# Graph attention over 8192 nodes: the opening's loads, the first gates and the order of first-band work rearranged

## The chip, the cores and the metric

The kernel runs on one core of a Trainium2 chip. Times are device microseconds of that core for one execution; runs of this kernel before the change spread from 975.62 to 975.95. The profile is one separate execution of the same program.

## What is computed

`x` is 8192 x 128 float32, `adj` 8192 x 8192 int32 of zeros and ones (256 MB, by far the largest input), `W` 128 x 128, `a` 256 x 1. Cut to what matters:

```python
h  = maximum(layernorm(x), 0)
Wh = h @ W
s1, s2 = Wh @ a[:128], Wh @ a[128:]
e  = leaky_relu(s1[:, None] + s2[None, :], 0.2)
att = softmax(where(adj > 0, e, -9e15), axis=1)
out = x + elu(att @ Wh)
```

## The kernel before

**Bands, chunks, units.** The 8192 output rows are 8 bands of 1024. For each band the 8192 columns are 8 chunks of 1024, and each chunk is 8 steps (`v` or `u`) of 128 columns. A band's chunk of `adj` (4 MB) is loaded as two units (2 MB each, `UNITS` = 16 for a band), and a unit as four DMAs of 512 KB by `load_unit` (L193, its DMA at L199): groups 0 and 1 by SyncE's queue (SP), 2 and 3 by ScalarE's (ACT). `raw` has four unit slots.

**The way of one unit.** ScalarE turns the integers into bytes, `form_gates` (L453, L458), into one of two `gate` slots, and counts `gate_ready`. VectorE transposes them, `turn_unit` (L743, L745; called by `turn_ahead`, L831), and counts `turned_ready`. For each step VectorE makes `weights = max(rbc, beta) * gate` (`weigh`, L767, 1024 wide), into one of four slots, and TensorE multiplies them with `wh` (`multiply`, L1074, L1078: 8 float32 matmuls, 16 entries in the trace). Exponentials are factored: `beta` and a factor of `wh` come from s2 (`source_factors`, L425), `rbc` from s1 (`exp_rows`, L467).

**The first band** does all this while the rows of `x` are still being prepared. Chunk n of `x` (`load_x`, L188, four DMAs of 128 KB) goes through `statistics(n, part)` on VectorE (L636), then for n = 0, 1 through `variances` and `deviations`, and for n >= 2 through `late_variances(n)` on GpSimd (L317): it adds up, signals `late_ready`, waits for `seeds(n)` of VectorE (L663: a first guess of the inverse square root), makes three Newton steps and signals `norm_ready`. Then follow `normalise` (GpSimd for n <= 2 except its first half, ScalarE from n = 3, L410), transposes on TensorE (`turn(2n)`, `turn(2n+1)`, L1030, L1040), `relu` on ScalarE (L416, L420), `products` on TensorE (L1044, L1050), `source_factors` on ScalarE, `take_products` on VectorE (L697), which counts `wh_ready`. `turn_z(1)` (L1058) and `exp_rows(1)` are for the second band.

**The first chunk** is special: `first_chunk` weighs the first 512 rows of all 8 steps (`weigh_half`, L753, multiplied by `multiply_half(v, 0, ...)`, L1097, L1101), then the other 512 (`weigh_other_half`, L761). Below, w'4 is the fifth step of this second half.

**Order.** Each engine works in the order in which the code is written, and a wait stops all that stands behind it on that engine. ScalarE also issues its half of the loads: `load_ahead(u)` (L499) issues unit u+2. From chunk 2 on, and in the bands after the first, the change leaves the order as it is (its `load_ahead` aside).

Of the kernel before, what the change touches and what calls it, by code (L numbers as in the profile page):

```python
# [13 lines left out]
P = 128  # L14
# [6 lines left out]
QUAD = 4  # L21
# [17 lines left out]
def graph_attention(nc, x, adj, w, a, out):  # L39
# [15 lines left out]
    ROWS_BEHIND = {0: 3, 2: 4, 4: 5, 6: 6, 8: 7}  # L55
# [6 lines left out]
    with ExitStack() as ctx:  # L62
# [20 lines left out]

# [11 lines left out]
        a21 = sb("a21", [P, 2])  # L95
        stats = sb("stats", [P, NT, 6])
# [35 lines left out]
        def product_banks(g):  # L132
# [4 lines left out]
        raw_in = [sem(f"raw_in{k}") for k in range(RAW_SLOTS)]  # L137
        r_stored, r_in = sem("r_stored"), sem("r_in")
# [4 lines left out]
        wt_turned, wt_ready, wa_done, wa_ready = (  # L143
            sem("wt_turned"), sem("wt_ready"), sem("wa_done"), sem("wa_ready"))
# [10 lines left out]
        first_gates, first_half = sem("first_gates"), sem("first_half")  # L155
# [45 lines left out]

        def store_band(eng, band, groups, signal):
# [12 lines left out]
        def _(sp):  # L215
# [9 lines left out]
            for k in range(1, EARLY + 1):  # L225
                for group in (0, 1):
                    load_x(sp, k, group)
            for u in range(RAW_SLOTS):
# [38 lines left out]
            def general_path():  # L267
                for k in range(EARLY + 1 + RAW_SLOTS // 2, CHUNKS):
                    load_rows(k, range(4))
                for k in range(RAW_SLOTS):  # L270
                    sp.wait_ge(raw_in[k], 64)
# [127 lines left out]
        def _(act):  # L399
            for k in range(EARLY + 1):  # L400
                for group in (2, 3):
                    load_x(act, k, group)
            load_unit(act, 0, 0, (2, 3))
# [36 lines left out]
            deviations(0)  # L440
            act.wait_ge(norms_done, 1)
            nc.scalar.activation(bound[:, :], ps[:, 1, 0:2], ACT.Sqrt, scale=float(F)).then_inc(bound_ready, 1)
            normalise(0, 0)
            for group in (2, 3):
                load_x(act, 3, group)
            load_unit(act, 0, 1, (2, 3))
            deviations(1)
            relu(0)
            relu(1)
            load_unit(act, 0, 2, (2, 3))  # L450

            def safe_path():
                def form_gates(band, u):  # L453
                    turn = u // RAW_SLOTS + 1
                    act.wait_ge(raw_in[u % RAW_SLOTS], band * (UNITS // RAW_SLOTS * 64) + turn * 64)
# [36 lines left out]
                def first_words():  # L492
                    act.wait_ge(raw_in[0], 64)
                    nc.scalar.activation(gate[:, 0, :, 0:P], raw[:, 0, :, 0:P], ACT.Sign).then_inc(first_gates, 1)  # L494
                    act.wait_ge(first_gates, 1)
                    act.wait_ge(first_half, 1)
                    act.sem_inc(gate_ready, 1)

# [13 lines left out]
                def first_band():  # L512
                    source_factors(0)
                    source_factors(1)
                    first_words()
                    load_rows(2)
# [3 lines left out]
                    load_ahead(1)  # L520
                    for u in range(1, UNITS):
                        form_gates(0, u)
                        if 2 <= u < UNITS - 1:
# [6 lines left out]
                        if u == 2:  # L530
                            relu(5)
                        if u == 3:
# [60 lines left out]
            def general_path():  # L593
                load_unit(act, 0, 3, (2, 3))
# [33 lines left out]
        def _(dve):  # L628
# [40 lines left out]
            dve.wait_ge(wt_turned, 1)  # L669
            nc.vector.tensor_copy(wt[:, :], ps[:, 4, 0:P]).then_inc(wt_ready, 1)  # L670
            for part in range(2):
                statistics(0, part)
            variances(0)
            dve.wait_ge(wa_done, 1)
            link(nc.vector.tensor_copy(wext[:, F:FE], ps[:, 5, 0:2]))
# [5 lines left out]
            deviations(0)  # L681
            for part in range(2):
                statistics(1, part)
# [6 lines left out]
            deviations(1)  # L690
            for part in range(2):
# [4 lines left out]
            def safe_path():  # L696
# [49 lines left out]

                def second_words():
                    dve.wait_ge(raw_in[0], 64)
                    words = slice(P, 2 * P)
                    nc.vector.tensor_scalar(gate[:, 0, :, words], raw[:, 0, :, words], 0, None, ALU.is_gt)\  # L750
                        .then_inc(first_half, 1)
# [83 lines left out]
                def first_chunk():  # L835
                    dve.wait_ge(r_ready, 1)
                    dve.wait_ge(turned_ready, 1)
                    for v in range(STEPS):
                        weigh_half(v)
                        if v == 1:  # L840
                            statistics(3, 0)
                        if v == 3:
                            statistics(3, 1)
                    turn_ahead(1)
                    dve.wait_ge(turned_ready, 2)
                    for v in range(STEPS):
                        weigh_other_half(v)
                        if v == 1:
# [72 lines left out]
                second_words()  # L921
# [3 lines left out]
                take_products(1)  # L925
                seeds(EARLY)
                dve.wait_ge(first_gates, 1)
                dve.wait_ge(first_half, 1)
# [91 lines left out]
        def _(pe):  # L1020
            pe.wait_ge(consts, 4)
            pe.wait_ge(w_in, 16)
            nc.tensor.transpose(ps[:, 4, 0:P], wext[:, 0:F], identf[:, :]).then_inc(wt_turned, 1)
            pe.wait_ge(wt_ready, 1)
            pe.wait_ge(a_in, 32)
# [227 lines left out]
```

## Time and profile before

| | us |
|---|---|
| median of 3 runs | 975.79 |
| lowest, highest | 975.62, 975.95 |
| the profiled execution | 976.71 |
| its span in the profile | 975.0 |

The span begins with the first instruction and ends with the last; what lies around it is 1.7 us. Times of rows are counted from its start. PE is TensorE, PEld its weight loads, DVE VectorE, ACT ScalarE, POOL GpSimd; SPq and ACTq are the sequencers that issue DMAs. TensorE's rows count a float32 matmul as two entries and a transpose as one. PEclk is the granted share of TensorE's clock, 1.00 being 2.4 GHz and 0.50 being 1.2 GHz.

### The profile page before, as it was taken

How to read it: one execution, taken by the hardware profiler on the slowest of the kernel's cores; microseconds unless marked ns; L12 is line 12 of the kernel's file. 1: busy time of each engine (PE TensorE's matmuls, PEld its weight loads, DVE VectorE, ACT ScalarE, POOL GpSimd, SP SyncE). 2: the span in 40 equal slices, each digit the busy share in tenths (PEclk: the TensorE clock that was granted, in tenths of full speed). 3: DMA queues.
4: the chain of work that ended last, by engine and by line, in shares of the span. 5: the costliest groups of instructions: out<-in, count | busy, mean ns of one | idle time of the engine just before them, and what ended most of it. 6: DMA issues, size and time to landing. Idle time of an engine off the chain costs nothing.

```text
span 975.0 us, 20816 instructions
## 1 busy us (share of the span) xinstructions
PE 950.0 (97%) x8427; PEld 946.0 (97%) x8427; DVE 858.7 (88%) x912; ACT 521.6 (54%) x309; POOL 61.2 (6%) x140
## 2 busy tenths in 40 slices
PE   4899999999999999999999999999999999999996
PEld 3899999999999999999999999999999999999995
DVE  5899889899888988899888998889888998889985
ACT  4678754655455545455445554555554654465520
POOL 3755200000000000000000000000000000000000
PEclk9999999999999999999999999999999999999998
DMA  9999999999999999999999999999999999999700
GB/s 269 306 344 338 326 249 295 338 289 357 313 297 295 301 327 299 299 284 324 315 293 291 277 354 293 295 290 296 330 310 290 290 317 303 276 308 289 226 0 25
DMA packets 276947, 280.75 MB, mean 288 GB/s; under 512 B 9696, under 2 KB 272032, under 8 KB 276896
## 3 DMA queue, kind: packets, MB, share of 16 engines
q1 hardware_dynamic: 140176, 143.48, 53.2%
q10 hardware_dynamic: 136720, 136.63, 50.8%
q8 instruction: 27, 0.44, 0.2%
q14 instruction: 24, 0.20, 0.1%
HBM read 275.84 MB, written 4.23 MB: 287 GB/s over the span
## 4 chain that ended last, share of the span: by engine, by line
PE 91%; DMA 6%; DVE 1%; ACT 1%; SPq 0%; issue 0%; ACTq 0%
PE ps L1078 90%; DMA raw<-in_adj 6%; PE ps L1050 1%; PE ps L1040 0%; SPq L190 0%; ACT big L420 0%; ACT gate L494 0%; DVE big L904 0%; ACT gate L458 0%; DVE big L915 0%; DVE obuf L918 0%; SPq L224 0%; SPq L199 0%; DVE big L912 0%; ACTq L190 0%
## 5 line engine op out<-in xcount | busy, mean ns | idle before, releaser
L1078 PE MATMUL ps<-wh,weights 128*128 (+1 forms) x8064 | 904.0, 275 | 1.1 <-DVE weights L769 1.1
L1078 PEld LDWEIGHTS ps<-wh,weights 128*128 128x128 f32 x8064 | 902.3, 192 | 1.4 <-issue 1.2
L769 DVE SCALAR_TENSOR_TENSOR weights<-big,beta 128x1024 f32<-128x1024 f32 x504 | 632.9, 1275 | 88.9 <-PE ps L1078 87.6
L458 ACT ACTIVATE gate<-raw 128x4096 uint8<-128x4096 int32 x127 | 459.7, 3620 | 358.8 <-DVE big L745 321.3
L745 DVE STREAM_TRANSPOSE big<-gate 128x1024 int32<-128x1024 int32 x128 | 158.5, 1238 | 1.9 <-ACT gate L458 1.8
L485 ACT ACTIVATE big<-ps,rden 128x128 f32<-128x128 f32 x56 | 15.2, 383 | 13.0 <-issue 13.0
L1101 PE MATMUL ps<-wh,weights 128*128 128x129 f32 x128 | 17.9, 297 | 1.6 <-ACT big L420 0.8
L585 ACT ACTIVATE big<-big 128x512 f32<-128x512 f32 x2 | 1.3, 630 | 33.9 <-DVE big L904 33.9
L1101 PEld LDWEIGHTS ps<-wh,weights 128*128 128x128 f32 x128 | 16.6, 209 | 2.6 <-DVE weights L763 1.4
L1050 PE MATMUL ps<-wext,big 128*128 128x130 f32 x128 | 16.9, 286 | 0.4 <-issue 0.4
L1050 PEld LDWEIGHTS ps<-wext,big 128*128 128x128 f32 x128 | 16.1, 202 | 0.8 <-issue 0.8
L811 DVE SCALAR_TENSOR_TENSOR big<-mean_wh,empty,big 128x128 f32<-128x128 f32 x56 | 15.3, 347 | 0.2
L640 DVE BATCH_NORM_STATS2 stats<-xs 128x6 f32<-128x128 f32 x64 | 13.6, 279 | 1.6 <-DMA xs<-in_x 1.2
L490 ACT ACTIVATE big<-big 128x1024 f32<-128x1024 f32 x7 | 7.4, 1058 | 10.2 <-issue 10.2
L420 ACT ACTIVATE big<-ps 128x512 f32<-128x512 f32 x16 | 9.5, 593 | 4.8 <-PE ps L1040 4.5
L702 DVE TENSOR_TENSOR wh<-ps,wh 128x512 f32<-128x512 f32 x16 | 10.8, 676 | 0.3 <-ACT beta L432 0.2
L431 ACT ACTIVATE wh<-ps,bias 128x4 f32<-128x4 f32 x16 | 4.2, 262 | 12.4 <-PE ps L1050 12.4
L412 ACT ACTIVATE obuf<-xs,shift,scale 128x128 f32<-128x128 f32 x24 | 9.5, 484 | 0.0
L822 DVE TENSOR_TENSOR big<-big 128x1024 f32<-128x1024 f32 x7 | 8.5, 1220 | 0.0
L827 DVE TENSOR_TENSOR obuf<-big,xs 128x1024 f32<-128x1024 f32 x7 | 8.3, 1184 | 0.0
L412 ACT ACTIVATE big<-xs,shift,scale 128x128 f32<-128x128 f32 x20 | 8.0, 483 | 0.0
L333 POOL TENSOR_TENSOR root<-root,late_var 128x8 f32<-128x8 f32 x18 | 7.7, 427 | 1.4
(101 smaller groups left out, 143.5 us busy)
## 6 DMA issues: line engine op xcount, KB each, us to landing
raw<-in_adj ACTq DMA_DIRECT2D x256, 512.0 KB, 10.8
raw<-in_adj SPq DMA_DIRECT2D x256, 512.0 KB, 11.7
out_x<-obuf SPq DMA_DIRECT2D x28, 128.0 KB, 9.1
big<-r_rows SPq DMA_DIRECT2D x6, 512.0 KB, 16.3
xs<-in_x ACTq DMA_DIRECT2D x16, 128.0 KB, 10.2
xs<-in_x SPq DMA_DIRECT2D x16, 128.0 KB, 9.6
out_x<-obuf SPq DMA_DIRECT2D x4, 64.0 KB, 1.7
out_x<-obuf ACTq DMA_DIRECT2D x4, 64.0 KB, 2.0
```

Of the source, the lines that this page charges most:

```text
L412: ins = nc.scalar.activation(xn[n % 2][:, odd * GROUP + u, :], xs[:, t, :], ACT.Identity, bias=shift[:, t:t + 1], scale=scale[:, t:t + 1])
L420: nc.scalar.activation(ht[:, g % 2, :], ps[:, xt_bank(g), :], ACT.Relu, scale=NORM, accum_out=hsum[:, g:g + 1]).then_inc(ht_ready, 1)
L458: nc.scalar.activation(gate[:, u % GATE_SLOTS, :, :], raw[:, u % RAW_SLOTS, :, :], ACT.Sign)\
L485: ins = nc.scalar.activation(hbuf[:, rows], columns, ACT.Copy, scale=by)
L640: ins = nc.vector.bn_stats(stats[:, t, :], xs[:, t, :])
L702: nc.vector.tensor_tensor(to[:, :, :, 0:F], source[:, :, :, 0:F], to[:, :, :, F:FD].to_broadcast([P, 2, 2, F]), ALU.mult)
L745: return nc.vector.transpose(turned[:, chunk, :, half * UNIT:(half + 1) * UNIT], words)
L769: nc.vector.scalar_tensor_tensor(weights[:, v % WT_SLOTS, :], rbc[:, half, :], beta[:, bass.ds(jt, 1)], turned_bytes[:, chunk, v // QUAD, ...
L811: ins = nc.vector.scalar_tensor_tensor(hbuf[:, rows], mean_wh[:, :], empty[:, t // BANK_TILES, t % BANK_TILES:t % BANK_TILES + 1], hbuf[:, ...
L1050: ins = nc.tensor.matmul(product_banks(g)[:, u // 2, u % 2 * FE:(u % 2 + 1) * FE], ht[:, g % 2, u * P:(u + 1) * P], wext[:, :], start=True ...
L1078: ins = nc.tensor.matmul(acc[half][:, t // BANK_TILES, t % BANK_TILES, 0:FD], weights[:, u % WT_SLOTS, t * P:(t + 1) * P], moving, start=s ...
L1101: ins = nc.tensor.matmul(acc[0][:, t // BANK_TILES, t % BANK_TILES, 0:FD], weights[:, v % WT_SLOTS, t * P:(t + 1) * P], wh[:, v, 0:FD], st ...
```

## The change

1. Loads. Both queues now load, in the same order: x chunk 0, half of W, x chunk 1, unit 0 (in 16 pieces of 128 KB, `load_first_unit`, counted by `unit0_in`), then x chunk 2. `a` comes as one row of 256 numbers rather than as two columns; TensorE turns it with two small matmuls. ScalarE issues the last two pieces of unit 0 after `deviations(0)`, unit 1's group 2 after `relu(1)`, its group 3 after `source_factors(1)`, and unit 2 after `relu(3)`. `load_ahead` starts at u = 1. SyncE loads all four groups of x chunk 3.
2. Unit 0's gates are both made by VectorE (`gate_words(0)` ahead of `statistics(2)` and the branch on `flag`, `gate_words(1)` behind `take_products(0)`). Before, ScalarE made one half (L494) and VectorE the other (L750).
3. ScalarE runs a tiny Exp ahead of its branch, so that the load of the exp table stands there.
4. `warm`, small matmuls whose result is not used: 5 after `wa`, 4 in place of 16 later.
5. The order of the first chunks on VectorE, TensorE and ScalarE.

```diff
@@ loads
-            sp.dma_start(wext[:, 0:F], w).then_inc(w_in, 16)
-            for group in (0, 1):
-                load_x(sp, 0, group)
-            for k in range(2):
-                sp.dma_start(a21[:, 1 - k:2 - k], a[k * F:(k + 1) * F, :]).then_inc(a_in, 16)
...
+            load_rows(0, (0, 1))
+            load_w(sp, 0)
+            load_rows(1, (0, 1))
+            sp.dma_start(a_row, a.rearrange("f o -> o f")).then_inc(a_in, 16)
+            load_first_unit(sp, 0, range(QUAD))
+            load_first_unit(sp, 1, range(QUAD))
+            load_rows(2, (0, 1))
+            load_rows(3, range(4))
...
+        def load_first_unit(eng, group, parts):
+            for b in parts:
+                rows = adj_runs[0][:, b, 0, :, group * RUN:(group + 1) * RUN]
+                eng.dma_start(raw[group * SQ:(group + 1) * SQ, 0, b * 4:(b + 1) * 4, :], rows).then_inc(unit0_in, 16)
@@ ScalarE, first band
-                    first_words()
-                    load_rows(2)
+                    load_unit(act, 0, 1, (3,))
                     exp_rows(0)
                     relu(2)
                     relu(3)
-                    load_ahead(1)
+                    load_unit(act, 0, 2, (2, 3))
+                    load_rows(2)
+                    act.wait_ge(word_gates, 2)
+                    act.sem_inc(gate_ready, 1)
                     for u in range(1, UNITS):
                         form_gates(0, u)
-                        if 2 <= u < UNITS - 1:
+                        if u < UNITS - 1:
                             load_ahead(u)
...
-                        if u == 2:
+                        if u == 3:
                             relu(5)
-                        if u == 3:
                             source_factors(4)
@@ VectorE
+            def gate_words(part):
+                dve.wait_ge(unit0_in, UNIT0_PIECES * 16)
+                words = slice(part * P, (part + 1) * P)
+                nc.vector.tensor_scalar(gate[:, 0, :, words], raw[:, 0, :, words], 0, None, ALU.is_gt)\
+                    .then_inc(word_gates, 1)
...
                         weigh_half(v)
                         if v == 1:
-                            statistics(3, 0)
-                        if v == 3:
-                            statistics(3, 1)
+                            take_products(1)
+                        if v == 2:
+                            seeds(EARLY)
+                        if v in (4, 6):
+                            statistics(3, v // 2 - 2)
...
                         weigh_other_half(v)
-                        if v == 1:
+                        if v == STEPS - 1:
                             seeds(3)
...
-                            if c == 1 and v in (1, 2):
-                                take_products(v + 3)
+                            if c == 1 and v in (2, 3):
+                                take_products(v + 2)
...
-                            if c + 3 < CHUNKS and v == (0 if c == 1 else 1):
+                            if c + 3 < CHUNKS and v == (6 if c == 1 else 1):
                                 seeds(c + 3)
@@ TensorE
-                        if v == 6:
-                            turn(4)
                         multiply_half(v, 0, half_ready, half_used)
                     for v in range(STEPS):
-                        if v == 1:
+                        if v == 4:
+                            turn(4)
+                        if v == 7:
                             turn(5)
-                        if v == 6:
-                            products(4)
-                            products(5)
                         multiply_half(v, 1, weights_ready, weights_used)
...
+                            if (c, u) == (1, 0):
+                                products(4)
+                                products(5)
-                            if u == 1 and n < CHUNKS:
+                            if u == (3 if c == 1 else 1) and n < CHUNKS:
                                 turn(2 * n)
-                            if u == 5 and n < CHUNKS:
+                            if u == (6 if c == 1 else 5) and n < CHUNKS:
                                 turn(2 * n + 1)
-                            if (c, u) == (1, 3):
+                            if (c, u) == (1, 4):
                                 pe.wait_ge(wh_ready, 6)
                                 turn_z(1)
```

TensorE in the first chunk (8 matmuls are one step; L1101 before is L1131 after, `turn` is L1040 and L1070, `products` L1050 and L1080). Before:

```order
L1101 MATMUL ps<-wh,weights 128x129 x8
L1040 MATMUL ps<-identf,big 128x128 x4
L1101 MATMUL ps<-wh,weights 128x129 x12
L1040 MATMUL ps<-identf,big 128x128 x4
L1101 MATMUL ps<-wh,weights 128x129 x20
L1050 MATMUL ps<-wext,big 128x130 x8
L1101 MATMUL ps<-wh,weights 128x129 x8
L1078 MATMUL ps<-wh,weights 128x129 x8
```

After:

```order
L1131 MATMUL ps<-wh,weights 128x129 x32
L1070 MATMUL ps<-identf,big 128x128 x4
L1131 MATMUL ps<-wh,weights 128x129 x12
L1070 MATMUL ps<-identf,big 128x128 x4
L1131 MATMUL ps<-wh,weights 128x129 x4
L1080 MATMUL ps<-wext,big 128x130 x8
L1108 MATMUL ps<-wh,weights 128x129 x24
```

`turn(4)`, the first four transposes, has moved from behind the sixth half step to behind the twelfth, `turn(5)` to behind the fifteenth, and `products(4)` and `products(5)` behind all sixteen.

VectorE from the middle of the first chunk's second half to chunk 1 (`seed` is `seeds`, STREAM_TRANSPOSE `turn_unit`; L763 and L783 are half steps, L769 and L789 whole ones). Before:

```order
L763 SCALAR_TENSOR_TENSOR weights<-big,beta 128x512
L745 STREAM_TRANSPOSE big<-gate 128x2x512
L763 SCALAR_TENSOR_TENSOR weights<-big,beta 128x512
L640 BN_STATS stats<-xs 128x6 x4
L763 SCALAR_TENSOR_TENSOR weights<-big,beta 128x512
L745 STREAM_TRANSPOSE big<-gate 128x2x512
L769 SCALAR_TENSOR_TENSOR weights<-big,beta 128x1024
L666 TENSOR_SCALAR seed<-late_var 128x8
L667 TENSOR_SCALAR seed<-seed 128x8
```

After:

```order
L783 SCALAR_TENSOR_TENSOR weights<-big,beta 128x512
L771 STREAM_TRANSPOSE big<-gate 128x2x512
L783 SCALAR_TENSOR_TENSOR weights<-big,beta 128x512
L657 BN_STATS stats<-xs 128x6 x4
L783 SCALAR_TENSOR_TENSOR weights<-big,beta 128x512
L683 TENSOR_SCALAR seed<-late_var 128x8
L684 TENSOR_SCALAR seed<-seed 128x8
L771 STREAM_TRANSPOSE big<-gate 128x2x512
L789 SCALAR_TENSOR_TENSOR weights<-big,beta 128x1024 x3
```

`seeds(3)`, which stood behind the second half step (w'1), now stands behind the last, w'7, and so behind the transpose of unit 2's gates; `seeds(4)`, which stood behind chunk 1's first step, stands behind its seventh (not in these rows).

## Rows read from the trace of the kernel before

**Rows 1.** The page: busy us of each engine, its share of the span, instructions.

```profile
PE 950.0 (97%) x8427; PEld 946.0 (97%) x8427; DVE 858.7 (88%) x912; ACT 521.6 (54%) x309; POOL 61.2 (6%) x140
```

**Rows 2.** Timeline of PE: start, us, engine, line, out<-in, entries, idle before.

```profile
25.15 3.78 PE L1101 MATMUL ps<-wh,weights 128*128 128x129 f32 x16 [0.85 <-ACT big L420]
...
37.82 3.19 PE L1101 MATMUL ps<-wh,weights 128*128 128x129 f32 x24
...
55.43 3.87 PE L1078 MATMUL ps<-wh,weights 128*128 128x129 f32 x32
...
69.00 7.31 PE L1078 MATMUL ps<-wh,weights 128*128 128x129 f32 x64
```

**Rows 3.** DMA issues of unit 0 by narrow windows: engine, KB, us from issue to landing.

```profile
raw<-in_adj ACTq DMA_DIRECT2D x1, 512.0 KB, 10.2
```

**Rows 4.** Chain of waits that ended last, opening: start, us, what.

```profile
6.11 13.74 DMA raw<-in_adj
```

**Rows 5.** Stretches: us, busy by engine (x), PEclk, DMA share, GB/s.

```profile
0.00:10.00 10.00, 1.59 (x5) 1.18 (x5) 3.82 (x23) 1.83 (x4) 1.89 (x10) 1.00 0.78 208
10.00:20.00 10.00, 7.42 (x40) 5.70 (x40) 4.56 (x27) 5.09 (x15) 6.73 (x12) 1.00 1.10 298
24.00:28.00 4.00, 3.15 (x15) 2.88 (x14) 3.88 (x11) 2.02 (x5) 3.34 (x9) 0.50 1.10 347
38.00:42.00 4.00, 3.49 (x29) 3.11 (x29) 3.96 (x12) 1.67 (x3) 3.27 (x10) 1.00 1.13 200
```

**Rows 6.** Timeline of ACT, its queue and DVE, up to the first half steps.

```profile
14.05 2.31 ACTq L199 DMA_DIRECT2D raw<-in_adj  x1
...
17.56 1.28 ACT L431 ACT_TABLE_LOAD   x1 [3.44 <-issue]
19.87 1.23 DVE L750 TENSOR_SCALAR gate<-raw 128x2048 uint8<-128x2048 int32 x1 [5.12 <-DMA raw<-in_adj]
22.89 1.25 DVE L745 STREAM_TRANSPOSE big<-gate 128x1024 int32<-128x1024 int32 x1
24.26 1.41 DVE L757 SCALAR_TENSOR_TENSOR weights<-big,beta 128x512 f32<-128x512 f32 x2
```

**Rows 7.** Timeline of ACT: a relu and the gates of units 2, 4.

```profile
34.90 0.60 ACT L420 ACTIVATE big<-ps 128x512 f32<-128x512 f32 x1 [1.80 <-PE ps L1040]
35.49 3.61 ACT L458 ACTIVATE gate<-raw 128x4096 uint8<-128x4096 int32 x1
46.44 3.19 ACT L412 ACTIVATE obuf<-xs,shift,scale 128x128 f32<-128x128 f32 x8
51.13 3.62 ACT L458 ACTIVATE gate<-raw 128x4096 uint8<-128x4096 int32 x1 [1.51 <-DMA raw<-in_adj]
```

**Rows 8.** Timeline of DVE, first chunk's end and chunk 1.

```profile
37.64 0.17 DVE L667 TENSOR_SCALAR seed<-seed 128x8 int32<-128x8 int32 x1
42.74 1.24 DVE L745 STREAM_TRANSPOSE big<-gate 128x1024 int32<-128x1024 int32 x1
44.53 0.86 DVE L640 BATCH_NORM_STATS2 stats<-xs 128x6 f32<-128x128 f32 x4
45.31 0.73 DVE L763 SCALAR_TENSOR_TENSOR weights<-big,beta 128x512 f32<-128x512 f32 x1
48.66 0.17 DVE L667 TENSOR_SCALAR seed<-seed 128x8 int32<-128x8 int32 x1
49.94 0.69 DVE L702 TENSOR_TENSOR wh<-ps,wh 128x512 f32<-128x512 f32 x1
55.95 1.25 DVE L769 SCALAR_TENSOR_TENSOR weights<-big,beta 128x1024 f32<-128x1024 f32 x1
```

**Rows 9.** Timeline of POOL: ends of two Newton chains, and pieces between.

```profile
43.53 0.23 POOL L337 TENSOR_SCALAR shift<-root 128x8 f32<-128x8 f32 x1
...
50.72 1.22 POOL L335 TENSOR_TENSOR scale<-seed,root 128x8 f32<-128x8 f32 x1
...
55.68 0.23 POOL L337 TENSOR_SCALAR shift<-root 128x8 f32<-128x8 f32 x1
```

More of the change, by code:

```diff
@@ L82, in graph_attention @@
         s2_all = big
+        a_row = weights[0:1, 0, 0:2 * F]
         xn = [hbuf.rearrange("p (t f) -> p t f", f=F), obuf[:, :].rearrange("p (t f) -> p t f", f=F)]
@@ L95, in graph_attention @@
         a21 = sb("a21", [P, 2])
+        spare = sb("spare", [P, 1])
         stats = sb("stats", [P, NT, 6])
@@ L269, in general_path @@
                     load_rows(k, range(4))
-                for k in range(RAW_SLOTS):
+                sp.wait_ge(unit0_in, UNIT0_PIECES * 16)
+                for k in range(1, RAW_SLOTS):
                     sp.wait_ge(raw_in[k], 64)
@@ L399, in _ @@
         def _(act):
[L400 to L403, printed above, removed]
+            for group in (2, 3):
+                load_x(act, 0, group)
+            load_w(act, 1)
+            for group in (2, 3):
+                load_x(act, 1, group)
+            load_first_unit(act, 2, range(QUAD))
+            load_first_unit(act, 3, (0, 1))
             def normalise(n, odd):
@@ L440, in _ @@
             deviations(0)
+            load_first_unit(act, 3, (2, 3))
+            normalise(0, 0)
+            for group in (2, 3):
+                load_x(act, 2, group)
             act.wait_ge(norms_done, 1)
             nc.scalar.activation(bound[:, :], ps[:, 1, 0:2], ACT.Sqrt, scale=float(F)).then_inc(bound_ready, 1)
[L443 to L446, printed above, removed]
+            relu(0)
             deviations(1)
-            relu(0)
             relu(1)
-            load_unit(act, 0, 2, (2, 3))
+            load_unit(act, 0, 1, (2,))
+            act.wait_ge(consts, 4)
+            nc.scalar.activation(spare[:, :], ones[:, 0:1], ACT.Exp)
             def safe_path():
                 def form_gates(band, u):
-                    turn = u // RAW_SLOTS + 1
-                    act.wait_ge(raw_in[u % RAW_SLOTS], band * (UNITS // RAW_SLOTS * 64) + turn * 64)
+                    act.wait_ge(raw_in[u % RAW_SLOTS], landed(band, u))
                     if not isinstance(band, int) or band * UNITS + u >= GATE_SLOTS:
@@ L593, in general_path @@
             def general_path():
-                load_unit(act, 0, 3, (2, 3))
+                load_unit(act, 0, 1, (3,))
+                for u in range(2, RAW_SLOTS):
+                    load_unit(act, 0, u, (2, 3))
                 for group in (2, 3):
@@ L673, in _ @@
             variances(0)
+            dve.wait_ge(wt_turned, 1)
+            nc.vector.tensor_copy(wt[:, :], ps[:, 4, 0:P]).then_inc(wt_ready, 1)
+            dve.wait_ge(a_turned, 1)
+            nc.vector.tensor_copy(a21[:, :], ps[:, 5, 0:2]).then_inc(wt_ready, 1)
+            deviations(0)
+            statistics(1, 0)
             dve.wait_ge(wa_done, 1)
-            link(nc.vector.tensor_copy(wext[:, F:FE], ps[:, 5, 0:2]))
+            link(nc.vector.tensor_copy(wext[:, F:FE], ps[:, 6, 0:2]))
             dve.sem_inc(wa_ready, 1)
@@ L680, in _ @@
             nc.vector.scalar_tensor_tensor(squares[:, 1:2], v, 0.0, v, ALU.min, ALU.mult).then_inc(squares_ready, 1)
-            deviations(0)
-            for part in range(2):
-                statistics(1, part)
+            statistics(1, 1)
             variances(1)
@@ L690, in _ @@
             deviations(1)
+            gate_words(0)
             for part in range(2):
@@ L924, in safe_path @@
                 take_products(0)
[L925 to L928, printed above, removed]
+                gate_words(1)
+                dve.wait_ge(word_gates, 2)
                 turn_unit(0, 0, 0).then_inc(turned_ready, 1)
@@ L1020, in _, with warm @@
         def _(pe):
+            def warm(count):
+                for k in range(count):
+                    nc.tensor.matmul(ps[:, 2, 0:BANK_TILES * FE], tiny[:, :],
+                                     mean_rows[:, :, :].rearrange("p t f -> p (t f)"), start=True, stop=True)
             pe.wait_ge(consts, 4)
-            pe.wait_ge(w_in, 16)
+            pe.wait_ge(w_in, 32)
             nc.tensor.transpose(ps[:, 4, 0:P], wext[:, 0:F], identf[:, :]).then_inc(wt_turned, 1)
-            pe.wait_ge(wt_ready, 1)
-            pe.wait_ge(a_in, 32)
-            nc.tensor.matmul(ps[:, 5, 0:2], wt[:, :], a21[:, :], start=True, stop=True).then_inc(wa_done, 1)
+            pe.wait_ge(a_in, 16)
+            for k in range(2):
+                ins = nc.tensor.matmul(ps[:, 5, 1 - k:2 - k], a_row[:, k * F:(k + 1) * F], ones[0:1, 0:1],
+                                       start=True, stop=True)
+            ins.then_inc(a_turned, 1)
+            pe.wait_ge(wt_ready, 2)
+            nc.tensor.matmul(ps[:, 6, 0:2], wt[:, :], a21[:, :], start=True, stop=True).then_inc(wa_done, 1)
+            warm(5)
             pe.wait_ge(squares_ready, 1)
@@ L1160, in band_of_products @@
                     chunk_of_products(band, CHUNKS - 1, half, stop=True)
-                def warm(count):
-                    for k in range(count):
-                        nc.tensor.matmul(ps[:, 2, 0:BANK_TILES * FE], tiny[:, :],
-                                         mean_rows[:, :, :].rearrange("p t f -> p (t f)"), start=True, stop=True)
                 products(0)
                 products(1)
-                warm(16)
+                warm(4)
                 turn_z(0)
```

39 lines of the change are left out of this document (16 added, 23 removed).

## The prediction

> **What bounds the kernel now.** I read the page first: TensorE is busy for 950.0 of 975.0 us [rows 1], so a change can only move the rest, and nearly all of that lies in the opening. Then the timeline of TensorE. The first real multiplication starts at 25.15 and the fourth step's multiplications of chunk 1 at 55.43; at 69.00 a row holds 64 entries, four steps, and 64 more start every 7.15 us (0.112 us an entry) [rows 2]. A step of 16 entries is thus 1.79 us. From the start of chunk 1 on TensorE hardly waits. What counts for the end is therefore by how much a given step deep in the first band comes earlier or later. I take chunk 2's fifth step, c2u4: today at 69.00 + 3 x 1.79 = 74.4.
>
> Then the stretches: the clock is at half (1.2 GHz) in 24 to 28 us [rows 5], since TensorE had stood before, and the first 120 entries take 41.01 - 25.15 = 15.9 us [rows 2] where 13.4 would do. The chain that ended last shows what holds the start: unit 0, whose DMA issued at 6.11 took 13.74 us [rows 4], so its gates start at 19.87 [rows 6].
>
> **Part 1, loads: unit 0 lands about 4 us earlier.** ScalarE's last share of unit 0, issued at 4.4, took 10.2 us [rows 3] and was there at 14.6; SyncE's came at 19.9 [rows 4]. With both queues carrying the same bytes they should meet in the middle, 17.2. x chunk 2, 0.52 MB, goes behind the unit; at 298 GB/s [rows 5] that is 1.7 us. So 15.5. The 16 small pieces and the row of `a` I cost at nothing: the same bytes, issued far ahead of the data. Bounds: 13.5 if the columns of `a` had slowed SyncE's queue, 18 if the balance brings nothing.
>
> A page speaks against the balance: the Trainium skill, DMA: Bandwidth & Descriptors, section Issuing engines are not separate DMA queues, says that DMAs of all issuing engines share the same 16 engines and that several issuers only save issue time. The trace has 200 GB/s in 38 to 42 us, when mainly SyncE's queue had work, against 347 before [rows 5]. By the page the unit would come at 19.9 - 1.7 = 18.2, and the sum below would be 2.7 us higher.
>
> **Part 2, VectorE up to the first weights: worth less.** Today, from landing to the first half step 24.26 - 19.87 = 4.4 us [rows 6]. Now `gate_words(0)` waits for the whole unit with `statistics(2)`, the branch and z behind it, work that lay in front of the landing. After 15.5: gates 1.2, wait for x chunk 2 0.5, eight statistics 1.7 (half of them 0.86 [rows 8]), the branch 1.2 (between ScalarE's last issue, over at 16.36, and its table load at 17.56 stands only its branch [rows 6]), z 0.3, `take_products(0)` 0.8, gates 1.2, transpose 1.2: first half step at 23.6, and TensorE starts at 24.3, 0.85 us earlier than 25.15. With the bounds of part 1, 22.3 to 26.8. The table load moved ahead (1.28 us [rows 6]) is hidden: ScalarE's factors, which today follow it at 18.84, come at 17.6 or sooner, and VectorE wants them at 20. The moved `warm` saves nothing, since the clock falls anyway when TensorE waits for z; so I keep the 2.3 us lost at half clock.
>
> **Part 3, the order: two new stops.** In ScalarE's order `relu(4)` stands ahead of unit 2's gates, and `relu(4)` waits for `turn(4)`. That was behind 6 half steps, is now behind 12. After 24.3 TensorE does 12 half steps (96 entries), `products(2)`, `(3)` (16), `turn(4)` (4): 116 x 0.112 + 2.3 = 15.3, so 39.5. Relu to gates 0.6, gates 3.6 [rows 7]: gate 2 is ready at 43.7. VectorE stands at `turn_ahead(2)` for it, some 4 us, with w'6, w'7 and now `seeds(3)` behind. (Before, the gates of unit 2 were ready at 39.1 [rows 7] and asked for at 42.74 [rows 8].) Then transpose 1.2, w'6 0.7, statistics 0.8, w'7 0.7, seeds 0.4 [rows 8]: seeds(3) at 47.4; today 37.8. Who waits: GpSimd's Newton steps, which end 5.95 us (37.81 to 43.76) or 7.1 us (48.83 to 55.91) after the seeds [rows 8, 9]; I take 6.2, nearer the first, because VectorE half stands: 53.6. ScalarE's `normalise(3)`, 3.2, stands ahead of unit 4's gates, 3.6 [rows 7]: 60.4. VectorE waits for these at chunk 1's fourth step, and `take_products(5)` stands behind: transpose 1.2, products 0.8: 62.3. TensorE's `turn_z(1)` waits for that, then starts c1u4 at 63.3. Today c1u4 starts one step after 55.43, at 57.2. **First stop: c1u4 6.1 us later**, the early start included. TensorE alone would have been there at about 58, so the price is the chain's.
>
> Second stop. `seeds(4)` now follows c1's seventh step; `seeds(5)` stays behind c2's second. From 62.3: three steps at 1.2 (1.25 [rows 8] less overlap), statistics 0.8, transpose 1.2, seeds 0.4: 68.3. Newton 6.5: 74.8. `normalise(4)` 3.2 on ScalarE, then unit 6's gates 3.6: 81.5; VectorE turns them (1.2) and makes c2's fifth weights (1.2) at 84.0. Meanwhile it also stood at `seeds(5)`, which needs GpSimd to have finished chunk 4, but that stop ends at about 77. **c2u4 starts at 84.1, against 74.4: 9.7 us later.** Beyond that GpSimd's seeds are again a chunk apart, as today, and VectorE, faster per chunk than TensorE, leads again. Before's own small waits in between are about 0.2. I take +9.5.
>
> **The sum.** Profiled execution 976.71 + 9.5 = 986.2; the median stands 0.92 below the profiled time, so 985.3. As GpSimd's steps are faster while VectorE stands (0.23 us against 1.22 beside a weighing [rows 9]), the second chain is more likely short than long: 985.0. Own range of this case 981 to 989.
>
> **Rivals.**
> - *Only the first stop counts.* If GpSimd runs its 14 steps at the fast pace all the time, an estimate of 14 x 0.28 = 3.9 us instead of 6.2 and 6.5, both later waits shrink: 9.5 - 2.3 - 2.6 = +4.6, 980.4. For it: the fast pieces [rows 9]. Against: VectorE transposes and weighs while the first chain runs.
> - *The start comes later too.* By the page's queues that are no queues, unit 0 at 18.2: +12.2, 988. If TensorE's clock falls in the second stop as well, 988 to 991. For it: it had fallen before 24 us [rows 5].
> - *Faster.* All after unit 0's landing moves with it, one for one. With the short Newton chains (+4.6) the break-even is a landing at 15.5 - 4.6 = 10.9. The 3.2 MB ahead of and in the unit are out of reach by then: 2.08 MB come in the first 10 us at today's 208 GB/s, and the other 1.1 MB need 3.2 us even at 347 [rows 5]; without the small packets of `a` it might be 12. It would take relu(4) not holding the gates of unit 2 as well. Then only the start counts: 0.85 to 2.9 us, 973 to 975.
> - *No difference:* the stops and the start cancel, 974 to 977.7.
>
> **How the numbers follow.** Forecast 0.59, one stop 0.17, later start too 0.10, faster 0.08, no difference 0.06. A measurement of this kernel can tell about 0.2%, 2 us. The range takes the forecast's case with the larger part of both neighbours: 978.5 to 989.5. Faster 0.08, same 0.06, slower 0.86.
>
> **What the profile of the changed kernel would show.** Unit 0's gates start at about 15.5; the first multiplication near 24.3. TensorE has a gap of about 4 us inside the first chunk's second half, in front of the 14th half step or so, with VectorE's transpose waiting for ScalarE's gates, and half clock after it. Then TensorE's transposes of z wait near 62 for `take_products(5)`; ScalarE's `normalise(3)` waits for GpSimd; VectorE waits at the seeds of chunk 5. If TensorE has no gap there, part 3 is wrong. If unit 0 lands after 18 us, part 1 is. If `turn(4)` ends well before 39, the count of entries or the clock is.

## The result, and the profile after

| | before | after |
|---|---|---|
| median of 3 runs | 975.79 | 987.8 |
| lowest, highest | 975.62, 975.95 | 986.78, 988.06 |
| the profiled execution | 976.71 | 987.8 |
| its span | 975.0 | 986.1 |

The changed kernel is slower: ratio 1.0115, 95% interval 1.0102 to 1.0129, 12.0 us on the medians and 11.1 us between the two profiled executions. The working below is in the time of the profiled ones. One execution of e6_newton1 (1011.64 us) and the profiled one of e9_whole (1028.36 us) were in a slower state of the chip, and no figure below rests on them. TensorE is again busy for nearly the whole span; its idle time lies in the opening. The timeline of TensorE after the change (start, us, engine, line, output and inputs, entries, idle before and what ended it), to be held against [rows 2]:

```profile
23.36 2.02 PE L1131 MATMUL ps<-wh,weights 128*128 128x129 f32 x16 [1.76 <-DVE weights L777]
...
34.00 1.16 PE L1131 MATMUL ps<-wh,weights 128*128 128x129 f32 x8 [1.47 <-DVE weights L783]
...
39.33 0.60 PE L1070 MATMUL ps<-identf,big 128*128 128x128 f32 x4
...
46.13 1.16 PE L1131 MATMUL ps<-wh,weights 128*128 128x129 f32 x8 [3.60 <-DVE weights L783]
...
63.23 1.09 PE L1092 MATMUL ps<-identf,zcol 128*128 128x128 f32 x8 [2.48 <-DVE wh L730]
64.41 5.45 PE L1108 MATMUL ps<-wh,weights 128*128 128x129 f32 x32
...
84.98 2.05 PE L1108 MATMUL ps<-wh,weights 128*128 128x129 f32 x16 [1.48 <-DVE weights L789]
```

The start is 1.8 us earlier (23.36 against 25.15). `turn(4)` is at 39.33. Then come the stop of 3.60 us ahead of w'6, the stop of 2.48 us at `turn_z(1)`, and the one of 1.48 us ahead of c2u4 (chunk 2's fifth step). Chunk 1's fifth step, c1u4, starts at 64.41, 7.2 us later than before (57.2), and c2u4 at 84.98, 10.6 us later than 74.4.

What VectorE waited for (same columns), which answers to [rows 6, 8]:

```profile
15.55 1.90 DVE L689 TENSOR_SCALAR gate<-raw 128x2048 uint8<-128x2048 int32 x1 [1.47 <-DMA raw<-in_adj]
17.38 1.63 DVE L657 BATCH_NORM_STATS2 stats<-xs 128x6 f32<-128x128 f32 x8
18.93 0.33 DVE L735 TENSOR_SCALAR zcol<-ps,bound 128x4 f32<-128x4 f32 x2
22.46 1.42 DVE L777 SCALAR_TENSOR_TENSOR weights<-big,beta 128x512 f32<-128x512 f32 x2
31.30 1.25 DVE L771 STREAM_TRANSPOSE big<-gate 128x1024 int32<-128x1024 int32 x1 [0.96 <-ACT gate L479]
44.20 1.25 DVE L771 STREAM_TRANSPOSE big<-gate 128x1024 int32<-128x1024 int32 x1 [2.88 <-ACT gate L479]
47.63 0.17 DVE L684 TENSOR_SCALAR seed<-seed 128x8 int32<-128x8 int32 x1
61.28 1.25 DVE L771 STREAM_TRANSPOSE big<-gate 128x1024 int32<-128x1024 int32 x1 [2.63 <-ACT gate L479]
77.30 0.17 DVE L683 TENSOR_SCALAR seed<-late_var 128x8 int32<-128x8 int32 x1 [4.78 <-POOL late_var L343]
```

And ScalarE, to be held against [rows 7]:

```profile
27.65 3.62 ACT L479 ACTIVATE gate<-raw 128x4096 uint8<-128x4096 int32 x1 [4.71 <-DMA raw<-in_adj]
...
39.97 0.60 ACT L440 ACTIVATE big<-ps 128x512 f32<-128x512 f32 x1 [8.09 <-PE ps L1070]
...
40.56 3.61 ACT L479 ACTIVATE gate<-raw 128x4096 uint8<-128x4096 int32 x1
...
54.54 0.49 ACT L432 ACTIVATE obuf<-xs,shift,scale 128x128 f32<-128x128 f32 x1 [2.03 <-POOLq L355]
...
57.65 3.60 ACT L479 ACTIVATE gate<-raw 128x4096 uint8<-128x4096 int32 x1
```

The chain reads off these rows: `turn(4)` 39.33, `relu(4)` 39.97 after 8.09 us of idling, unit 2's gates 40.56, their transpose 44.20, `seeds(3)` done at 47.80, GpSimd's Newton steps (below), `normalise(3)` 54.54, unit 4's gates 57.65, their transpose 61.28, `take_products(5)`, `turn_z(1)` 63.23. GpSimd's last instruction of that chain:

```profile
54.23 0.23 POOL L354 TENSOR_SCALAR shift<-root 128x8 f32<-128x8 f32 x1
```

It ends 6.66 us after the seeds, between the 5.95 and 7.1 of before. Stretches of the changed kernel (columns as in [rows 5]):

```profile
24.00:28.00 4.00, 4.00 (x38) 4.00 (x37) 3.97 (x12) 0.35 (x1) 2.10 (x5) 1.00 1.10 345
42.00:46.00 4.00, 0.53 (x5) 0.33 (x3) 1.80 (x3) 4.00 (x2) 0.00 (x0) 1.00 1.11 206
46.00:50.00 4.00, 3.87 (x23) 3.87 (x24) 3.93 (x10) 2.36 (x3) 1.72 (x6) 0.67 1.12 254
66.00:70.00 4.00, 4.00 (x30) 4.00 (x29) 3.96 (x6) 1.58 (x2) 0.99 (x1) 0.78 1.10 244
```

TensorE's granted clock is full in 24 to 28 us, where it was at half before; it is below full after the stop ahead of w'6 (0.67) and after the one at `turn_z(1)` (0.80 in 62 to 66, 0.78 in 66 to 70), and full after the one ahead of c2u4 (82 to 90 us). In 42 to 46 us only 206 GB/s come in: ScalarE's sequencer had stood at `relu(4)`, so its half of unit 4 was only issued at 40.07, and hardly any of that data moved before 46.5. VectorE also waited 3.24 us for rows of x, until 56.59, and TensorE 0.85 us ahead of chunk 1's fourth step; that lies inside the wait for unit 4's gates (ready at 61.25) and costs nothing at the end.

### The profile page after: what moved, and what is told of

Same layout as the page of the kernel before. It is cut to its first block, busy times and chain, and to the rows that moved or that the text cites. A ratio compares the mean times of both kernels' runs of the same rounds, so it can differ in the third digit from the quotient of the medians.

```text
span 986.1 us, 20823 instructions
## 1 busy us (share of the span) xinstructions
PE 954.7 (97%) x8424; PEld 948.4 (96%) x8424; DVE 862.1 (87%) x914; ACT 520.1 (53%) x309; POOL 60.0 (6%) x140
## 4 chain that ended last, share of the span: by engine, by line
PE 91%; DVE 4%; ACT 2%; DMA 1%; POOL 1%; issue 1%; ACTq 0%; SPq 0%; POOLq 0%; DVEq 0%
PE ps L1108 89%; ACT gate L479 1%; PE ps L1080 1%; DMA raw<-in_adj 1%; DVE weights L789 1%; DVE big L771 1%; DVE weights L783 1%; PE ps L1070 0%; DMA weights<-in_L_gnn_a 0%; DVE stats L657 0%; POOL root L351 0%; POOL root L350 0%; ACTq L202 0%; POOL root L349 0%; POOL scale L352 0%
## 5 line engine op out<-in xcount | busy, mean ns | idle before, releaser
L789 DVE SCALAR_TENSOR_TENSOR weights<-big,beta 128x1024 f32<-128x1024 f32 x504 | 632.7, 1275 | 88.2 <-PE ps L1108 86.3
L1131 PE MATMUL ps<-wh,weights 128*128 128x129 f32 x128 | 17.8, 290 | 8.0 <-DVE weights L783 6.2
L1131 PEld LDWEIGHTS ps<-wh,weights 128*128 128x128 f32 x128 | 16.0, 200 | 9.6 <-DVE weights L783 7.6
L1080 PE MATMUL ps<-wext,big 128*128 128x130 f32 x128 | 18.2, 301 | 0.7 <-issue 0.7
L1080 PEld LDWEIGHTS ps<-wext,big 128*128 128x128 f32 x128 | 17.4, 216 | 1.1 <-issue 1.1
L783 DVE SCALAR_TENSOR_TENSOR weights<-big,beta 128x512 f32<-128x512 f32 x8 | 8.0, 1023 | 0.0
```

What stands on the lines that cost most here:

```text
L783: nc.vector.scalar_tensor_tensor(weights[:, v % WT_SLOTS, UNIT:BAND], rbc[:, 0, UNIT:BAND], beta[:, v:v + 1], turned_bytes[:, 0, v // QUAD ...
L789: nc.vector.scalar_tensor_tensor(weights[:, v % WT_SLOTS, :], rbc[:, half, :], beta[:, bass.ds(jt, 1)], turned_bytes[:, chunk, v // QUAD, ...
L1080: ins = nc.tensor.matmul(product_banks(g)[:, u // 2, u % 2 * FE:(u % 2 + 1) * FE], ht[:, g % 2, u * P:(u + 1) * P], wext[:, :], start=True ...
L1131: ins = nc.tensor.matmul(acc[0][:, t // BANK_TILES, t % BANK_TILES, 0:FD], weights[:, v % WT_SLOTS, t * P:(t + 1) * P], wh[:, v, 0:FD], st ...
```

## The experiments

The theory: the 11 us are the two chains that the new order makes, one through `relu(4)` and unit 2's gates, one through the late seeds and GpSimd. The rival: the loads, which also changed. The kernel before, run beside each of them, had medians of 975.5 to 976.2, so differences of less than about 1 us between two of these runs say nothing.

**e1_relu4**, the first wait taken away:

```diff
                             source_factors(3)
-                            relu(4)
+                        if u == 2:
+                            relu(4)
```

> The changed kernel with one edit: relu(4) on ScalarE stands behind the gates of unit 2, as relu(5) stands behind those of unit 3, so these gates no longer wait for turn(4). Theory (order): in the changed kernel VectorE stood 2.88 us at unit 2's transpose (until 44.20) and TensorE 3.60 us ahead of 46.13, with half clock after it. Both go; seeds(3) still stands behind the last half step and comes some 3 to 4 us earlier than 47.8; the later stop at seeds(4) and seeds(5) stays. 4 to 5.5 us less than 987.8: 982.3 to 983.8. Rival (loads): what costs is that the transfers of the units land late; then the gates of unit 2 wait for data instead, and the time stays within 1 us of 987.8.

Measured: 984.76, 3.0 us less than 987.8 and ratio 1.0086 (1.0069 to 1.0103) to before. The direction is the theory's, the size 1 us short of its range (4 to 5.5 us less). The unit's gates started at 34.68, when their data was there, and the stop ahead of w'6 fell to 0.63 us. But the chain behind the seeds stayed, and TensorE now stood there longer, with the clock near half afterwards (0.59 and 0.55 in the stretches 58 to 62 and 62 to 66):

```profile
60.40 1.97 PE L1093 MATMUL ps<-identf,zcol 128*128 128x128 f32 x8 [4.47 <-DVE wh L731]
```

**e2_seeds**, the second:

```diff
                         weigh_other_half(v)
-                        if v == STEPS - 1:
-                            seeds(3)
...
                         if v == 5:
+                            seeds(3)
                             turn_ahead(2)
...
-                            if c + 3 < CHUNKS and v == (6 if c == 1 else 1):
+                            if c + 3 < CHUNKS and v == (0 if c == 1 else 1):
```

> The changed kernel with seeds(3) ahead of the transpose of unit 2's gates (behind w'5), where VectorE is about to stand anyway, and seeds(4) behind chunk 1's first step as before the change. relu(4) stays ahead of unit 2's gates. Theory (order): the first stop (3.60 us on TensorE ahead of 46.13) stays, but GpSimd's Newton chain starts at about 41.5 instead of 47.9, ScalarE's normalise(3) waits for nothing, chunk 1's fifth step comes about 4 us earlier than 64.4, and VectorE's 4.78 us at seeds(5) go. 5 to 7 us less than 987.8: 981 to 983. Rival (loads): within 1 us of 987.8.

Measured: 982.87 (981.06 to 985.65), ratio 1.0061 (1.0044 to 1.0078): 4.9 us less, inside the theory's 981 to 983 though its four runs are 4.6 us apart. The stop ahead of w'6 stayed at 3.59 us; `normalise(3)` ran at 52.12 right behind `source_factors(5)`, the wait at `turn_z(1)` fell to 0.47 us and VectorE's at `seeds(5)` is gone.

**e3_both**, both edits:

> The changed kernel with both edits, relu(4) behind the gates of unit 2, and the seeds early. Theory (order): no stop is left after the first chunk; the start is 1.8 us earlier than before the change (23.36 against 25.15), of which the wait for unit 1 (27.65) and what TensorE loses while VectorE catches up take most. 974.5 to 977.5. If the two stops added up only in part, 978 to 980. Rival (loads): 986 or more.

Measured: 976.54 (976.3 to 977.15), ratio 1.0002 (0.9993 to 1.0012). 11.3 us less than the changed kernel. The two edits alone give 3.0 and 4.9, together 11.3: with one of the two waits gone the other still holds what follows, as the wait of 4.47 us in e1_relu4 and the stop of 3.59 us in e2_seeds show. TensorE's rows around the same places:

```profile
42.78 1.16 PE L1131 MATMUL ps<-wh,weights 128*128 128x129 f32 x8 [0.91 <-DVE weights L784]
...
56.36 1.09 PE L1092 MATMUL ps<-identf,zcol 128*128 128x128 f32 x8 [0.17 <-DVE wh L731]
```

**e4_old_order**, all loads, gates and tables of the changed kernel, with the order before:

```diff
-                        if v == 1:
-                            take_products(1)
-                        if v == 2:
-                            seeds(EARLY)
-                        if v in (4, 6):
-                            statistics(3, v // 2 - 2)
+                        if v == 1:
+                            statistics(3, 0)
+                        if v == 3:
+                            statistics(3, 1)
...
+                        if v == 6:
+                            turn(4)
                         multiply_half(v, 0, half_ready, half_used)
```

(and so for `seeds(2)`, `seeds(3)`, `seeds(4)`, `turn(5)`, `products(4)`, `products(5)`, `relu(5)`, `take_products(1)`, `(4)`, `(5)`, `turn(6)`, `turn(7)`, `turn_z(1)`.)

> The changed kernel's loads, its gates by VectorE, its a as one row, its exp table and its warm matmuls, but the order of work in the first chunks on VectorE, TensorE and ScalarE as before the change (statistics, seeds, take_products, turn, relu and products where they stood). Theory (order): the two stops are gone, 976 to 979; turn(4) may wait for GpSimd, since seeds(2) can come no earlier than 22. Rival (loads): 986 or more, since all loads are those of the changed kernel.

Measured: 975.34, ratio 1.0011 (0.998 to 1.0042); nine of its ten runs took 975.09 to 977.46 and one, unexplained, 989.61, which widens the interval. So the loads, the gates by VectorE, the exp table and the `warm` matmuls cost nothing that can be measured, and the order costs all of the 12 us. This is a little better than I expected: `turn(4)` hardly waited. The same kernel tells that the loads gain nothing that can be measured either, which is the next question.

**e6_newton1**: GpSimd's part of the second chain made shorter.

```diff
-                for k in range(3):
+                for k in range(1):
                     of = seed[:, :].bitcast(F32) if k == 0 else r
```

> The changed kernel with one Newton step instead of three in late_variances: eight GpSimd instructions fewer per chunk; this leaves out part of the computation (the inverse square root of chunks 2 and up is less exact). The orders are those of the changed kernel. Theory (the stops in chunks 1 and 2 are GpSimd's chain behind the late seeds): the first chain, 47.9 to 54.46, and the second, 69.0 to 75.7, are each 3 to 4.5 us shorter, but the first then ends ahead of source_factors(5) at 52.5 on ScalarE, which gives 2; with the wait at seeds(5) shorter too, 4 to 6 us less than 987.8: 982 to 984. Rival (VectorE's or TensorE's own work, or the gates of unit 4 by their data): within 1.5 us of 987.8.

Measured: 983.36, ratio 1.0083 (1.0062 to 1.0103): 4.4 us less, in the theory's range. Six GpSimd instructions after the seeds now take 1.65 us:

```profile
45.95 0.20 POOL L349 TENSOR_TENSOR root<-seed 128x8 f32<-128x8 f32 x1 [9.53 <-DVE seed L684]
...
47.37 0.23 POOL L354 TENSOR_SCALAR shift<-root 128x8 f32<-128x8 f32 x1
```

The wait at `turn_z(1)` fell from 2.48 to 0.87 us, and the stop ahead of w'6 stayed at 3.60. Not all of the gain comes from the two late chains. w'6 started at 44.21, 1.9 us earlier than in the changed kernel (46.13): unit 0 landed earlier in this execution, so that TensorE started at 22.63, and GpSimd, with a shorter first chain too, was through with `normalise(2)` at 33.8, so that w'0 to w'2 took VectorE 2.86 us together in place of 4.25. From w'6 to c2u4 (79.53, against 84.98) another 3.5 us went, and these are the late chains'. GpSimd's chain is thus part of the cost.

**Where the earlier start goes: e7_both_unit1, e8_old_unit1, e5_unit1.** In all kernels with the new loads unit 0 is there 4 us earlier, and unit 1 (27.65, against 27.02 before) is not. One edit, laid on e3_both, on e4_old_order and on the changed kernel:

```diff
-            load_unit(act, 0, 1, (2,))
+            load_unit(act, 0, 1, (2, 3))
...
                     source_factors(1)
-                    load_unit(act, 0, 1, (3,))
```

> e3_both with unit 1's group 3 issued by ScalarE right behind its group 2 (at about 14.4) rather than behind source_factors(1) (at 18.2). In e3_both the gates of unit 1 waited for data until 27.0, with 4.7 us idle on ScalarE, and TensorE stood 1.5 us ahead of w'0. Theory (unit 1's late landing takes the earlier start back): it lands 1 to 2.5 us earlier, TensorE's stop goes, 974.5 to 975.5. Rival (the queues are full anyway, the bytes ahead of unit 1 set its landing): it lands within 0.5 us of 27.0 and the time is e3_both's, 976.5 within 0.6.

> e4_old_order with the same edit, unit 1's group 3 issued right behind group 2. Theory: 0.5 to 1.5 us less than e4_old_order's 975.34. Rival: no difference beyond 0.6 us.

> The changed kernel with unit 1's group 3 issued right behind group 2, orders as in the changed kernel. If unit 1 lands earlier, turn(4) and all behind it come up to 1.5 us earlier: 986.3 to 987.8. If it does not, 987.8.

Measured: 976.56, 975.37 and 987.17, against 976.54, 975.34 and 987.8 without it; unit 1's gates at 27.51, 27.26 and 27.17. The late issue is not the reason; unit 1's gates had stood at 27.00, 27.50 and 27.65, so they moved by half a microsecond at most, and not always to the earlier side. For e7 and e8 the rival, that there is no difference, holds; e5_unit1's time fits both of its expectations, 986.3 to 987.8 or 987.8. Queues in 16 to 18 us of the changed kernel (q1 is SyncE's, q10 ScalarE's: packets, MB, share of 16 engines):

```profile
q1 hardware_dynamic: 402, 0.51, 109.5%
q10 hardware_dynamic: 10, 0.00, 0.9%
```

ScalarE's DMA of unit 1 had been issued at 13.72, and from about 16 us on nothing else stood in its queue, yet it moved nothing in this stretch, while the other queue was full; with two DMAs issued (e8_old_unit1) it was the same.

**e11_rows3**: on e4_old_order, x chunk 3 shared by both queues.

```diff
-            load_rows(3, range(4))
+            load_rows(3, (0, 1))
...
-            for group in (2, 3):
-                load_x(act, 2, group)
+            for k in (2, 3):
+                for group in (2, 3):
+                    load_x(act, k, group)
```

> e4_old_order with x chunk 3 shared by both queues again (groups 2 and 3 by ScalarE behind its share of chunk 2) instead of all four groups by SyncE. In the changed kernel and in e4_old_order SyncE's queue moved 1.04 and 1.09 MB in 15 to 20 us and ScalarE's 0.24 and 0.14, where both moved 0.8 before the change; so I hold that unit 1 lands late (27 to 28, no earlier than before the change, although unit 0 comes 4 us earlier) because SyncE's queue has 0.26 MB more ahead of it and works alone. Theory: unit 1's gates start 1 to 1.5 us earlier, at 26 to 26.5, and the time is 974 to 975. Rival (ScalarE's queue is short of work for another reason): gates at 27 or later, 975.3 within 0.6.

Measured: 975.41, ratio 0.9995 (0.9986 to 1.0004). Unit 1's gates started at 26.77, 0.7 us earlier than in e4_old_order, less than I had expected, and the time is that of the rival, and also that of the kernel before. Units 2 and 3 hold it: unit 3's gates waited for data until 41.86, in e4_old_order too, and before the change until 42.33. The first step of chunk 1 is at 48.22 in both and was at 48.69.

```profile
41.86 3.62 ACT L480 ACTIVATE gate<-raw 128x4096 uint8<-128x4096 int32 x1 [2.80 <-DMA raw<-in_adj]
```

**e9_whole and e12_whole**, one kernel: unit 0 in four DMAs instead of 16. **e10_columns**: `a` as two columns.

```diff
+            eng.dma_start(raw[group * SQ:(group + 1) * SQ, 0, :, :].rearrange("p (b q) j -> p b q j", q=4),
+                          rows.rearrange("x b k q j -> x b (k q) j")).then_inc(unit0_in, 16)
```

```diff
-            sp.dma_start(a_row, a.rearrange("f o -> o f")).then_inc(a_in, 16)
+            for k in range(2):
+                sp.dma_start(a21[:, 1 - k:2 - k], a[k * F:(k + 1) * F, :]).then_inc(a_in, 16)
```

> The changed kernel with unit 0 in four DMAs of 512 KB instead of 16 of 128 KB; all of ScalarE's share is then issued ahead of its first work. Nothing else differs. In the changed kernel VectorE's first gates started at 15.55. Theory (bytes and balance set the landing, not the number of DMAs): 15.0 to 16.2, and the time stays within 1.5 us of 987.8. Rival (many DMAs cost, by a fixed price of each): earlier than 14.5. Rival (pieces help, since they spread over the engines): later than 17.

> The kernel of e9_whole again, the changed kernel with unit 0 in four DMAs of 512 KB, for a landing in an undisturbed execution. Expectation as there: first gates at 15.0 to 16.2 and the time within 1.5 us of 987.8 if bytes and balance set the landing; 17 or later, as in e9_whole's disturbed profile (17.70), if the 16 pieces themselves bring the unit in earlier.

> The changed kernel with a loaded as two columns of 128 numbers on SyncE's queue, at the place where the row is loaded, and without TensorE's two small matmuls and VectorE's copy. Before the change the two columns stood ahead of x chunk 1 on that queue. Theory (balance moved unit 0 from 19.87 to 15.55, the columns held SyncE's queue up only briefly): first gates at 16 to 17. Rival (the small packets of the columns were most of it): first gates at 18 or later, and the time 2 us or more above 987.8.

Measured: 987.46 for e12_whole (e9_whole's one run that counts took 989.35) and 987.44 for e10_columns. VectorE's first gates in e12_whole and in e10_columns:

```profile
17.07 1.35 DVE L689 TENSOR_SCALAR gate<-raw 128x2048 uint8<-128x2048 int32 x1 [3.02 <-DMA raw<-in_adj]
```

```profile
16.49 1.62 DVE L690 TENSOR_SCALAR gate<-raw 128x2048 uint8<-128x2048 int32 x1 [2.75 <-DMA raw<-in_adj]
```

In the ten profiles with both the pieces and the row VectorE's first gates started between 14.28 and 16.18, 15.1 in the mean. So without the pieces unit 0 is there about 2 us later, against my expectation of 15.0 to 16.2; that edit also lets ScalarE issue its whole share ahead of its first work. The columns lie in the expected range, but 16.49 is only 0.3 us above the latest of the ten, so their price, 1.4 us against the mean, is not certain. One profile each stands behind these two. None of it reaches the end, as the order's chains come after it.

## Why the prediction was right, and where its sizes were off

The direction, the two stops and their places are as predicted, and the time of 987.8 lies in the range. The forecast of 985.0 was 2.8 us low, and several terms agree only because errors cancel. Step by step, forecast against measured:

- Unit 0's landing, 15.5 against 15.55: the total is right largely by luck. The sum gave the balance 2.7 us and x chunk 2's place 1.7, and the pieces and the row of `a` nothing. By the two profiles above the pieces bring about 1.9 us and the row perhaps 1.4; if these add up, about 1.4 of the 4.7 us between 19.87 and the mean of 15.1 is left for balance and place together, where the sum had 4.4. Neither of these two was tried alone.
- First half step, 23.6 against 22.46; TensorE's start, 24.3 against 23.36. The branch (1.2) did not show at all: `statistics(2)` ended at 19.01 and z began at 18.93 in rows that overlap. The wait for x chunk 2 (0.5) is hidden behind the first gates, which took 1.90 us in place of 1.2; in e3_both, where they took 1.23, VectorE did wait 0.48 for these rows.
- I kept 2.3 us lost at half clock (15.9 - 13.4 would even be 2.5). The changed kernel ran at full clock there. This term was wrong, and the moved `warm` is a candidate for it, not tried alone: it ends at 19.5, and z comes at 19.31, so TensorE did not stand in between. e1_relu4, e2_seeds and e11_rows3, with the same `warm` matmuls, were at 0.83 in 20 to 30 us, so it does not hold each time.
- Two things are missing in the sum. Unit 1's gates started at 27.65, and TensorE stood 1.47 us ahead of w'0. Then w'0, w'1 and w'2 took VectorE 1.36, 1.52 and 1.52 us in place of 0.73, beside GpSimd's `normalise(2)`. Together this took back the earlier start and the clock: `turn(4)` ended at 39.9, forecast 39.5. That agreement, on which the first stop rests, is luck too: 0.9 and 2.3 us gained, 3.6 lost.
- First stop: unit 2's gates ready at 44.2 (43.7), seeds 47.8 (47.4), Newton 6.66 us (6.2), unit 4's gates ready at 61.25 (60.4), c1u4 at 64.41 (63.3).
- Second stop: seeds(4) at 68.9 (68.3), `normalise(4)` able to start at 75.8 (74.8), c2u4 at 84.98 (84.1). From c1u4 to c2u4 that is 20.6 us, forecast 20.8.
- Behind c2u4 another 0.6 us is lost, in waits of 0.27 and 0.29 and what goes with them; I had cost nothing there, so 10.6 became 11.1. The rest of the miss is in the reference: before, the profiled execution was 0.92 above its median; after, it was at the median.

The miss of 2.8 us is thus 1.1 up to c2u4, all of it from the first stop (0.4 by `turn(4)`, 0.5 by GpSimd's 6.66 us, 0.2 behind; the 0.2 that the second stop fell short went into the 0.2 taken off for small waits), 0.5 behind c2u4, 0.9 in the reference, and 0.3 from my guess that the second chain would be "more likely short than long"; its GpSimd part took 6.8 us in place of 6.5, so the guess was the wrong way round.

The rivals: *only the first stop counts* needed Newton chains of 3.9 us; they took 6.66 and 6.8, and e2_seeds' edit alone gives 4.9 us. *The start comes later too* has the number nearest to the result, 988, but not for its reason: the start was 1.8 us earlier, not later. TensorE's clock did fall after the stop at `turn_z(1)`, and 32 entries from 64.41 on took 5.3 us in place of 3.6, but the steps up to c2u4 were no longer than forecast; after the stop ahead of c2u4 it stayed full. *Faster* is out of reach for another reason than its break-even: e4_old_order has neither stop and is no faster than before beyond what can be measured, since units 1 to 3 land when they did.

On the page's rule: the Trainium skill, DMA: Bandwidth & Descriptors, section Issuing engines are not separate DMA queues, says that issuing from several engines saves only issue time. By it the prediction had unit 0 at 18.2. The landing at 15.55 does not decide this, since the pieces and the row can account for the difference. The rates do: 206 GB/s in 42 to 46 us, when only SyncE's queue moved data, against 345 in 24 to 28 us with both. Here the measurement decides. [rows 5] says the same, but for another reason than the prediction gave: in 38 to 42 us of the kernel before, ScalarE's queue did have work. 1.3 MB had been issued on it from 35.33 on, and next to nothing moved before 42 (40 to 42 us, SyncE's queue and ScalarE's):

```profile
q1 hardware_dynamic: 384, 0.38, 110.5%
q10 hardware_dynamic: 1, 0.00, 0.3%
```

No version ran faster than the kernel before by more than a measurement can tell: e11_rows3's ratio is 0.9995 (0.9986 to 1.0004), e8_old_unit1's 1.0 (0.999 to 1.0009).

## What to carry to other kernels

Before work is moved behind other work on one engine, write down for each moved instruction who waits for it, and what stands behind that one in its own order; here `turn(4)` moved by six half steps held ScalarE, its gates, VectorE and GpSimd's seeds in turn. Two such chains hide each other: undoing one gave 3.0 or 4.9 us and both gave 11.3, so a single undone edit may make a cause look small. And a transfer that lands 4 us earlier is worth nothing if the next ones land when they did.

## What the runs showed of the hardware that I had not expected

**A queue that is issued into late moves nothing for a while.** ScalarE's DMA issued at 13.72, with nothing else of its queue left from about 16 us on, moved no data in 16 to 18 us, and 0.08 MB in 18 to 20, while SyncE's queue took all engines; in 20 to 22 both moved about 0.35 MB. It is no single case: what ScalarE issued at 35.33 in the kernel before moved from 42 on, and what it issued at 40.07 in the changed kernel from 46.5 on. In all three the queue's data came about 5.5 to 7 us after the issue, while SyncE's queue alone moved about 200 GB/s. In e4_old_order and e3_both ScalarE issued the same unit at 34.6 to 34.7, and the one before it at 27.0 to 27.5 rather than at 24.35 as before the change; there both queues moved 0.28 MB or more in every 2 us from 36 to 48. Giving it a second DMA at once (e8_old_unit1) or x rows at 9.5 (e11_rows3, 0.07 MB in 16 to 18) changed little. Why is open.

**VectorE's weighing is slower beside GpSimd's wide instructions.** w'0, the first half step of the second half, took 1.36 us instead of 0.73 while GpSimd ran its 128x512 subtractions and products of `normalise(2)`:

```profile
32.58 1.36 DVE L783 SCALAR_TENSOR_TENSOR weights<-big,beta 128x512 f32<-128x512 f32 x1
```

```profile
32.36 1.04 POOL L325 TENSOR_TENSOR big<-xs,mean 128x512 f32<-128x512 f32 x1
33.48 1.37 POOL L326 TENSOR_TENSOR big<-big,scale 128x512 f32<-128x512 f32 x1
```

GpSimd's small steps stretch in turn, from 0.20 to 1.22 [rows 9]. No run was made to try the two apart, but e6_newton1 comes near it: there GpSimd was through with these instructions at 33.8, and w'0 to w'2, from 32.16 on, took 2.86 us together in place of 4.25.

**The granted clock in the same stretch differs between executions of nearly the same opening**: 1.00 in 20 to 30 us in the changed kernel and e3_both, 0.83 in e1_relu4 and e2_seeds, whose openings have the same instructions up to there. How long TensorE stood ahead of its first multiplication does not sort them: 2.09 us in e1_relu4, at 0.83, and 2.09 in e5_unit1 and 3.10 in e8_old_unit1, both at 1.00.
